# Query projection in one plain fp32 multiply instead of three split passes, with three rotating row buffers

**Trace summary.** How to read it: one execution, slowest core, us unless ns; L and a number is a source line. 1 busy time by engine, 2 the same in 40 slices (tenths; PEclk the granted TensorE clock), 3 DMA queues, 4 the chain that set the end, 5 groups by cost and what they waited for, 6 DMA issues and landing times.

```text
span 250.3 us, 3924 instructions; the slowest of 8 cores (246.7 to 250.3 us)
## 1 busy us (share of the span) xinstructions
PE 233.7 (93%) x1218; PEld 184.9 (74%) x1218; DVE 184.5 (74%) x304; ACT 147.0 (59%) x411; POOL 162.7 (65%) x173
## 2 busy tenths in 40 slices
PE   6399989996898999999899999999999999999995
PEld 4288868874786888888577786777676767688884
DVE  1488889765929887577889899969994387477643
ACT  4368847477277676754576766585558666443220
POOL 1068999956969799832668698589758998322000
PEclk9679999999799999999999999999999999999999
DMA  6999427046000000000999930403999999900001
GB/s 145 196 323 267 124 63 191 0 78 176 0 1 0 3 0 0 3 1 20 265 205 241 230 132 1 152 18 69 141 149 217 222 155 162 185 6 0 3 3 42
DMA packets 8451, 26.22 MB, mean 105 GB/s; under 512 B 1392, under 2 KB 2032, under 8 KB 6768
## 3 DMA queue, kind: packets, MB, share of 16 engines
q0 software_dynamic: 1152, 9.44, 23.1%
q1 hardware_dynamic: 7280, 16.54, 22.8%
HBM read 35.15 MB, written 0.26 MB: 141 GB/s over the span
## 4 chain that ended last, share of the span: by engine, by line
PE 69%; POOL 11%; DMA 6%; DVE 6%; issue 3%; ACT 3%; SPq 1%; DVEq 0%; POOLq 0%; ACTq 0%
PE banks L473 5%; PE banks L479 5%; PE banks L482 5%; PE banks L541 5%; PE banks L733 4%; PE banks L603 4%; PE banks L634 4%; PE banks L565 4%; PE banks L564 4%; PE banks L563 4%; PE banks L600 4%; PE banks L601 4%; DMA work_plain<-in_x 3%; DMA kv_plain<-in_wk 3%; POOL work_plain L1014 3%
## 5 line engine op out<-in xcount | busy, mean ns | idle before, releaser
L1107 POOL TENSOR_TENSOR work<-work_plain,work 128x512 fp32r<-128x512 f32 x48 | 61.5, 1291 | 21.5 <-ACT work L945 20.3
L942 ACT ACTIVATE work_plain<-banks 128x512 f32<-128x512 f32 x48 | 28.9, 602 | 29.5 <-DVE banks L1319 27.3
L1242 DVE TENSOR_REDUCE mx<-banks 128x1 f32<-128x512 f32 (+1 forms) x48 | 31.7, 682 | 8.5 <-PE banks L541 8.4
L473 PE MATMUL banks<-work 128*128 128x512 f32 x108 | 30.6, 404 | 1.2 <-ACT work L814 1.2
L479 PE MATMUL banks<-work 128*128 128x512 f32 x108 | 29.2, 390 | 0.0
L482 PE MATMUL banks<-work 128*128 128x512 f32 x108 | 29.2, 390 | 0.0
L945 ACT ACTIVATE work<-banks 128x512 fp32r<-128x512 f32 x48 | 28.9, 603 | 0.0
L1312 DVE TENSOR_TENSOR banks<-banks,work_plain 128x512 f32<-128x512 f32 x39 | 26.9, 689 | 0.8 <-ACT work_plain L942 0.3
L1050 POOL TENSOR_TENSOR work_plain<-work_plain 128x512 f32<-128x512 f32 x16 | 23.7, 1484 | 3.3 <-ACT work_plain L875 1.5
L875 ACT ACTIVATE work_plain<-banks,rr 128x128 f32<-128x128 f32 x64 | 18.3, 378 | 10.0 <-POOL rr L1041 8.9
L473 PEld LDWEIGHTS banks<-work 128*128 128x128 f32 x108 | 20.3, 194 | 5.0 <-issue 1.4
(11 more groups left out here) (163 smaller groups left out, 540.6 us busy)
## 6 DMA issues: line engine op xcount, KB each, us to landing
kv<-in_wexp POOLq DMA_DIRECT2D x6, 1152.0 KB, 19.1
kv_plain<-in_wq SPq DMA_DIRECT2D x4, 1024.0 KB, 8.6
work_plain<-in_wo SPq DMA_DIRECT2D x4, 1024.0 KB, 10.8
work<-in_wexp POOLq DMA_DIRECT2D x2, 1152.0 KB, 23.1
q_plain<-in_ctxt SPq DMA_DIRECT2D x8, 256.0 KB, 4.0
work_plain<-in_sw SPq DMA_DIRECT2D x1, 1536.0 KB, 28.3
kv_plain<-in_wk SPq DMA_DIRECT2D x4, 256.0 KB, 6.4
kv_plain<-in_wv SPq DMA_DIRECT2D x4, 256.0 KB, 8.9
```

The lines of the kernel that those rows point to most:

```text
L473: pe.matmul(ps, high[:, c], weights[:, 0, c], start=(c == 0), stop=False)
L942: act.activation(p[:, s % RING], ps_s[s % RING], ACT.Exp, scale=SCALE).then_inc(p_done, 1)
L1107: pool.tensor_tensor(pl[:, s % RING], p[:, s % RING], ph[:, s % RING].bitcast(F32), ALU.subtract)\
L1242: dve.tensor_reduce(mx[:, g % 2, heads[0]:heads[1], c:c + 1].rearrange("p h a -> p (h a)"), ps_m[max_bank(j)][:, 0:count * n].rearrange("p ...
```

**Starting point.**

| what | value |
|---|---|
| median of 3 runs | 254.52 us (253.65 to 254.63) |
| the profiled execution's own time / span of its slowest core | 252.35 us / 250.3 us |
| PE / DVE / POOL / ACT busy over the span | 93% / 74% / 65% / 59% |
| PE busy in 20 to 35, 35 to 50, 50 to 65, 65 to 80 us | 13.77, 15.00, 11.38, 13.91 us |
| PE busy in 80 to 95, 95 to 110, 110 to 130 us | 15.00, 15.00, 18.83 us |
| granted PE clock in 50 to 65 and 65 to 80 us | 0.93, 0.95 |
| POOL busy in 20 to 35, 35 to 50, 50 to 65 us | 14.07, 14.32, 9.76 us |
| transposes of one unit after 63.41 us (one of 0.47, seven of 0.21 us) | to 65.38 us |
| PE wait for DVE's split of a turned unit, ending 63.4 us | 2.5 us |
| other PE waits in 20 to 115 us | 1.2 us for ACT (high half), 1.2 us for DVE (normalised x), 1.1 us for DVE (maxima) |

**Reference program.**

```python
xn = layernorm(x)                                   # (2, 512, 512)
q = rope(rms_norm((xn @ Wq.T).reshape(2, 512, 16, 128)))
kv_in = concat([ctx, xn], axis=1)                   # (2, 1536, 512)
k = rope(rms_norm((kv_in @ Wk.T).reshape(2, 1536, 4, 128)))
v = (kv_in @ Wv.T).reshape(2, 1536, 4, 128)
x = x + softmax(q @ k.T / sqrt(128)) @ v @ Wo.T     # each k/v head serves 4 query heads
x = x + ffn(layernorm(x))                           # 8 experts, top 2, and a shared one
```

**Modification.** Query weights are loaded in fp32 into a double buffer (`wqs`) and multiplied as they are, with the core's own transposed rows kept in fp32 (`x_own`), four plain fp32 multiplies per unit. The high and low copies of the query weights, on ACT, DVE and POOL, are gone. The own tile no longer holds a slot, and slots rotate by three over all tiles. The loads of x tile 3 and of the last query weights change places, as do context tile 6 and query weights 2, and the waits ahead of the weight loads are others.

```diff
-SLOT = {i: (2 if i in (OWN, LAST) else i % 2 if i < OWN else (i - 1) % 2) for i in range(KT)}
+SLOTS = 3
+SLOT = {i: i % SLOTS for i in range(KT)}
...
-        wqs = part(4 * W, 2 * W, F32R).rearrange("p (j c d) -> p j c d", j=2, c=DC)
+        wqs = part(4 * W, 2 * W).rearrange("p (j c d) -> p j c d", j=2, c=DC)
...
+        x_own = kv_plain[:, :, KEYS + LAST * P:KEYS + KT * P]
...
                 def load_wq(g):
-                    if g < 2:
-                        for done, pieces in ((w_low, DC),) if g == 0 else ((wv_low[0], DC // 2), (wv_low[1], DC // 2)):
-                            sp.wait_ge(done, pieces)
-                    else:
-                        for done in wq_low:
-                            sp.wait_ge(done, DC // 2 * (g - 1))
-                    sp.dma_start(wraw[g % 2], wq[g]).then_inc(wq_loaded[g % 2], 16)
+                    if g >= 2:
+                        sp.wait_ge(unit_mm, UNIT["q", g - 2] + 1)
+                    sp.dma_start(wqs[:, g % 2], wq[g]).then_inc(wq_loaded[g % 2], 16)
...
                 load_c(5)
+                load_c(6)
                 load_wq(2)
-                load_c(6)
                 load_c(7)
-                load_wq(3)
                 sp.wait_ge(x_turned, 2)
                 sp.dma_start(xring[:, 1], x[:, 3]).then_inc(x_loaded[3], 16)
+                load_wq(3)
...
+                    if kind == "q":
+                        pe.wait_ge(own_copied, 1)
+                        pe.wait_ge(wq_loaded[i % 2], 16 * (i // 2 + 1))
+                        for c in range(DC):
+                            mm = pe.matmul(ps, x_own[:, c], wqs[:, i % 2, c], start=(c == 0), stop=(c == DC - 1))
+                        mm.then_inc(unit_mm, 1)
+                        return
...
                 def high(i):
-                    if i == LAST:
-                        act.wait_ge(unit_mm, UNIT["q", KVH - 1] + 1)
-                    elif BEFORE[i] is not None:
-                        act.wait_ge(unit_mm, UNIT["k", BEFORE[i]] + 1)
-                        act.wait_ge(v_mm, BEFORE[i] + 1)
+                    if i >= SLOTS:
+                        act.wait_ge(unit_mm, UNIT["k", i - SLOTS] + 1)
+                        act.wait_ge(v_mm, i - SLOTS + 1)
...
+                        if i == OWN:
+                            copy(x_own, src).then_inc(own_copied, 1)
...
-                def query_weights_high(g, c):
-                    act.wait_ge(wq_loaded[g % 2], 16 * (g // 2 + 1))
-                    if g:
-                        act.wait_ge(unit_mm, UNIT["q", g - 1] + 1)
-                    copy(wqs[:, 0, c], wraw[g % 2][:, c]).then_inc(w_high, 1)
...
-                def query_weights_low(g, c):
-                    pool.wait_ge(w_high, DC * (2 + g) + c + 1)
-                    pool.tensor_tensor(wqs[:, 1, c], wraw[g % 2][:, c], wqs[:, 0, c].bitcast(F32), ALU.subtract)\
-                        .then_inc(wq_low[1], 1)
```

More of the change, by code:

```diff
@@ L37 @@
 LAST = KT - 1
-SLOT = {i: (2 if i in (OWN, LAST) else i % 2 if i < OWN else (i - 1) % 2) for i in range(KT)}
-BEFORE = {i: max((j for j in range(i) if SLOT[j] == SLOT[i]), default=None) for i in range(KT)}
+SLOTS = 3
+SLOT = {i: i % SLOTS for i in range(KT)}
 PROJ = [
@@ L219, in build @@
         craw = q_plain[:, KVH - 1, :, :].rearrange("p j (c k) -> p j c k", c=DC)
+        x_own = kv_plain[:, :, KEYS + LAST * P:KEYS + KT * P]
+        assert KVH == DC and UNIT["q", KVH - 1] < UNIT["k", LAST]
         wraw = [kv_plain[:, :, k * KEYS + CB * P:(k + 1) * KEYS] for k in (2, 3)]
@@ L319, in build @@
         wv_low = [sem(f"wv_low{j}") for j in range(2)]
-        wq_low = [sem(f"wq_low{j}") for j in range(2)]
         stat_done, mv_done, vare_done, rstd_done = sem("stat_done"), sem("mv_done"), sem("vare_done"), sem("rstd_done")
@@ L324, in build @@
         kn_copied, squared, rms_eps, rms_done = sem("kn_copied"), sem("squared"), sem("rms_eps"), sem("rms_done")
-        direct_done, rot_done = sem("direct_done"), sem("rot_done")
+        direct_done, rot_done, own_copied = sem("direct_done"), sem("rot_done"), sem("own_copied")
         unit_turned, k_high, k_low, v_high, v_low = (
@@ L457, in project @@
                     n = PROJ.index((kind, i))
-                    tile = OWN if kind == "q" else i
-                    weights = {"k": wkv[:, 0], "v": wkv[:, 1], "q": wqs}[kind]
                     if n >= len(ps_p) and first == 0:
@@ L466, in project @@
                             pe.wait_ge(kn_copied, REP * (UNIT[before, j] + 1))
-                    pe.wait_ge(st_high, tile + 1)
-                    if kind == "q" or (kind, i) == ("v", 0):
-                        pe.wait_ge(w_high, DC * (2 if kind == "v" else 3 + i))
                     ps = bank(kind, i)
-                    high, low = st[:, SLOT[tile], 0], st[:, SLOT[tile], 1]
+                    if kind == "q":
[5 more added lines that the diff above has]
+                        return
+                    pe.wait_ge(st_high, i + 1)
+                    if (kind, i) == ("v", 0):
+                        pe.wait_ge(w_high, DC * 2)
+                    weights = wkv[:, 0 if kind == "k" else 1]
+                    high, low = st[:, SLOT[i], 0], st[:, SLOT[i], 1]
                     for c in range(first, last):
@@ L474, in project @@
                     for c in range(first, last):
-                        if kind == "q":
-                            pe.wait_ge(wq_low[c % 2], DC // 2 * i + c // 2 + 1)
-                        elif (kind, i) == ("v", 0):
+                        if (kind, i) == ("v", 0):
                             pe.wait_ge(wv_low[c % 2], c // 2 + 1)
                         pe.matmul(ps, high[:, c], weights[:, 1, c], start=False, stop=False)
-                    pe.wait_ge(st_low, tile + 1)
+                    pe.wait_ge(st_low, i + 1)
                     for c in range(first, last):
@@ L522, in turn_x @@
                         pe.wait_ge(st_low, X_TILES[m - 1] + 1)
+                    if m == 1:
+                        pe.wait_ge(own_copied, 1)
                     for c in range(DC):
@@ L879, in value_high @@
                     act.wait_ge(v_mm, i + 1)
-                    if i == CB:
-                        for done in wq_low:
-                            act.wait_ge(done, DC // 2 * (KVH - 1))
                     copy(vh[:, :, i * P:(i + 1) * P], per_head(bank("v", i))).then_inc(v_high, 1)
@@ L904, in _ @@
                     (value_weights_high, 2), (value_weights_high, 3), (squares, "k", 0), (sines, 0),
[L905 to L918, removed]
@@ L919, in _ @@
-                    (query_weights_high, 3, 1), (normed, "k", 8), (query_weights_high, 3, 2), (high, 10),
-                    (turned_high, "k", 7), (query_weights_high, 3, 3), (normed, "q", 2), (value_high, 8),
+                    (squares, "k", 1), (normed, "k", 0), (high, 2), (normed, "k", 1), (value_high, 0), (high, 3),
+                    (value_high, 1), (high, 4), (squares, "k", 2), (squares, "k", 3), (normed, "k", 2), (sines, 1),
+                    (value_high, 2), (normed, "k", 3), (high, 5), (turned_high, "k", 0), (turned_high, "k", 1),
@@ new lines, in _ @@
+                    (value_high, 3), (squares, "q", 0), (value_high, 4), (normed, "q", 0), (high, 6),
+                    (squares, "k", 4), (sines, 2), (normed, "k", 4), (squares, "k", 5), (value_high, 5), (high, 7),
+                    (squares, "k", 6), (turned_high, "k", 2), (normed, "k", 5), (squares, "k", 7),
+                    (turned_high, "k", 3), (turned_high, "q", 0), (normed, "k", 6), (high, 8), (value_high, 6),
+                    (normed, "k", 7), (squares, "q", 1), (turned_high, "k", 4), (squares, "k", 8), (normed, "q", 1),
@@ L921, in _ @@
+                    (high, 9), (value_high, 7), (turned_high, "k", 5), (squares, "q", 2), (turned_high, "k", 6),
+                    (normed, "k", 8), (high, 10), (turned_high, "k", 7), (normed, "q", 2), (value_high, 8),
                     (squares, "k", 9), (turned_high, "q", 1), (turned_high, "k", 8), (normed, "k", 9),
                     (squares, "q", 3), (high, 11), (squares, "k", 10), (normed, "q", 3), (turned_high, "q", 2),
-                    (normed, "k", 10), (squares, "k", 11), (turned_high, "k", 9), (value_high, 9),
@@ L924, in _ @@
-                    (normed, "k", 11), (turned_high, "q", 3), (value_high, 10), (turned_high, "k", 10),
-                    (turned_high, "k", 11), (value_high, 11),
+                    (normed, "k", 10), (squares, "k", 11), (turned_high, "k", 9), (value_high, 9), (normed, "k", 11),
+                    (turned_high, "q", 3), (value_high, 10), (turned_high, "k", 10), (turned_high, "k", 11),
+                    (value_high, 11),
                 ):
@@ L1078, in _ @@
                     (value_weights_low, 1), (value_weights_low, 3), (rms, "k", 0), (rsqrt, 0), (rms, "k", 1),
[L1079 to L1088, removed]
```

(57 more changed lines are left out.)

**Effect.** Change in run time: -2.4%.

| | kernel before | changed |
|---|---|---|
| median of the runs | 254.43 us (253.65 to 254.63) | 248.37 us (246.95 to 248.68) |
| ratio, 95% interval | | 0.9757 [0.9714, 0.9799] |
| span of the cores in the profiled execution | 246.7 to 250.3 us | 244.3 to 246.5 us |
| stage: first multiply after the first key unit to the first score multiply, by core | 98.4 to 100.9 us, median 99.25 | 95.7 to 97.3 us, median 96.15 |
| from the first score multiply to the end, median core | 134.05 us | 134.1 us |

The kernel is 2.4% faster. In the two traces nearly everything that differs lies in the first stage: on the median core it is 3.1 us shorter, and what follows takes the same time to 0.1 us (one core of the kernel before took 135.9 us for it; more on this at the end).

The account below looks back on a forecast made before the run. TensorE was taken to set the pace from about 15 to 115 us; +2.7 for fp32 and -5.7 for stall, slow stretch and holes gave -3.0, cut to -2.5: 252.0 us, range 249.8 to 254.9.

Parts of the forecast that it names:

- the cost of fp32: Query units on TensorE: four fp32 multiplies take 3.44 us against 2.76 us, +2.7 us over four units.
- none of them sets the pace for long: ScalarE, GpSimd and VectorE: some 10 us of query weight work removed on each, little of it won directly.
- the gain was taken off a median: Whole kernel: a gain of 2.5 us, read from the profile, gave a forecast of 252.0 us.
- the stall behind the load of x: Hole from 60.9 us: TensorE stood 2.5 us for VectorE, which awaited the fourth row tile; expected gone.
- the slow stretch after it: After that hole TensorE's clock fell, slowing transposes and the next four multiplies; 1.5 us expected to go.
- the sum of -3.0 us: All terms together: +2.7 us for fp32 less 5.7 us of stall, slow stretch and filled holes.
- "about half" of the remaining holes: TensorE's other holes in 20 to 80 us, 1.2 + 1.1 + 1.1 us: 1.7 us filled by shorter queues.
- some of the stall would return: Part of the removed stall was expected back at another wait, taking the gain from -3.0 to -2.5 us.

Follow-up runs that it names:

- second measurement: The changed kernel timed again with no edit, on the same chip as its variant, beside the kernel before: 248.1 us, ratio 0.9838 [0.9781, 0.9895].

**Why the prediction was wrong, and what was right in it.**

The forecast was 252.0 us, faster with 0.66; measured were 248.4 us, below its range of 249.8 to 254.9. The direction was right, and so was the cost of fp32. What failed was the step that said of ScalarE, VectorE and GpSimd that none of them sets the pace for long, so that little is won by shortening their lists; and the gain was taken off a median that the profile does not stand for.

**The main cause of the measured outcome** is that the split of the query weights, 16 copies on ScalarE and 16 subtractions on VectorE and GpSimd, is gone, and TensorE no longer waits for these engines: its waits in the first stage fell from 5.0 us (median core) to nothing on five cores and at most 1.0 us on the others. With that work put back into the changed kernel, written to unused space, the first stage went from 96.15 to 99.45 us and the kernel to 1.0027 [0.9962, 1.0092] of the one before: the gain was gone. Second comes the order of the loads: with the fourth tile of x merely loaded ahead of the last query weights, the kernel before had a stage of 97.3 us for 99.25. Added up, -3.3 us for the shorter lists, -1.95 for the load order and +2.6 to +2.9 for fp32 make -2.35 to -2.65, against -3.1 measured between the traces of before and after; the parts were taken in different kernels, and the rest stays open. The third slot brings nothing: with the old slots the stage took 95.9 us.

**Right: fp32 costs TensorE +2.7 us, in full.** A query unit takes 3.44 us in the trace, as computed from one fp32 multiply elsewhere in the kernel. With twelve short passes in its place the stage was 2.6 to 2.9 us shorter. The Trainium skill, "FP8 and Floating Point Precision", section "TensorE Precision Notes", says that true fp32 makes four passes through the array; by that rule a multiply costs four single passes, and the trace comes near it, with 0.86 us against 4 x 0.23 = 0.92.

**Right in the cause, but for one core only: the stall behind the load of x goes (2.5 us), and the slow stretch after it (1.5).** The stall went with the load order alone, on all cores. The 2.5 us were those of the slowest core, though; the others had stalled 0.7 to 1.8 us there. And the clock fell after it on that core alone (0.50 from 63.4 to 65.4 us); on the other seven it was 1.00 all through 55 to 70 us. So the sum of -3.0 us stands for one core, and that it comes so near the median core's -3.1 is chance: the stage of the core that it was read from fell by 3.9 us, from 100.9 to 97.0.

**Wrong, the smaller part, 1.5 us: none of the side engines was said to set the pace for long, so "about half" of the remaining holes would be filled, and some of the stall would return.** The forecast had 2.5 us, the profiled executions differ by 4.0. Nothing returned. On the slowest core of before TensorE waited 6.0 us in the stage, and on the same core of the changed kernel 0.6 us: 5.4 us won, where 2.5 + 1.7 were counted and 0.5 of it taken back. The premise fails in the trace of before itself. There the chain of work that ended last left TensorE from 20.6 to 63.4 us, and 22.8 us of this were GpSimd's, with two subtractions of query weights in it (1.27 and 1.49 us), one on VectorE (0.99) and one copy on ScalarE (0.53); the forecast was read from the end of that stretch, from 53 us on. TensorE was busy all of 35 to 50 us meanwhile, so its holes did not show it. GpSimd was busy over 14 of 15 us in two stretches running, every step behind a subtraction came later by it, and without the subtractions the load of x was requested 6 us earlier. Nor was it GpSimd alone: with the split put back but for GpSimd's eight subtractions, GpSimd was gone from the chain, yet the stage took 98.2 us, and TensorE waited for ScalarE's copies instead. The holes are also larger than the waits show: a multiply is shown for 0.39 us while the next can start after 0.23, so each wait hides some 0.16 us, an estimated 0.6 us for the four of them.

**Wrong, the larger part, 2.1 us: a gain read from one profile was taken off the median of the timed runs.** The profiled executions took 252.35 us before and 248.33 us after, 4.0 us less. But the timed kernel before was at 254.4 us, and the timed changed one at 248.4: the gap of 2.1 us between the timed kernel before and its own profiled execution is not there in the changed kernel. In the second measurement, over twelve executions of the kernel before and four of the changed one, the mean span of the median core went from 247.6 to 245.0 us (-2.6) and that of the slowest core from 250.0 to 246.1 (-3.9). The metric is the slowest of eight cores, and before it lay 2.4 us above the median core, after 1.1. The trace of before shows two ways in which a core comes to be late. Its slowest one had the longest stall, 2.5 us, then multiplied at a lower clock, and needed 100.9 us for the stage, the others 98.4 to 99.5. Its second slowest, core 0 with 249.4 us, had a stage of 99.2 us as the others, but took 135.9 us for what follows, for 134.0 to 134.3 on the other seven. There the clock fell at the start of the attention loop, as the rows of core 0 and core 1 show (start and end, length, busy time and count of PE, PEld, DVE, ACT, POOL, granted clock, DMA share, GB/s):

```profile
120.00:125.00 5.00, 5.00 (x17) 3.95 (x16) 2.06 (x4) 0.91 (x2) 1.14 (x1) 0.70 1.07 198
120.00:125.00 5.00, 4.69 (x20) 3.69 (x20) 3.25 (x7) 2.01 (x5) 2.47 (x2) 1.00 1.04 198
```

This second way does not go with the change. It is on none of the eight cores in the first trace of the changed kernel and on one in the second, on three with the old slots put back into the changed kernel, and on two of the kernel before with only the load order changed. So the first trace of the changed kernel was also lucky. Which of the two spreads the cores in ordinary executions, and by how much, is not shown. And the 6.1 us of the first measurement (254.4 to 248.4) against the 4.1 of the second (252.2 to 248.1) is left open: the changed kernel takes the same in both, 248.4 and 248.1 us, the kernel before does not, and no trace of one of its 254 us executions exists.

**What to carry to other kernels.**

When the engine that sets the pace has holes, follow the chain that ended last back through the whole stage, and not only to the last hole, and look at how full the engines are that feed it in the stretches ahead of the holes. One that is busy 14 of 15 us can pass what is taken off its list on to all that follows, and extra work on the pacing engine can pay for that (here +2.7 us of multiplies, and 5.0 us of waits gone). A small load that a critical step waits for should not be queued behind a large one that is needed later. With several cores and the slowest as the metric, read a forecast's terms from more cores than one, as a stall and a slow stretch of one core are not those of the others, and put the timed runs and the profile's own time side by side before a gain of the one is taken off the other.

**What the runs showed of the hardware that was not expected.**

- A longer stall cost more than its length. On the core of the kernel before whose TensorE had waited 2.5 us, the granted clock was 0.50 for the next 2.0 us, the lower of its two levels (1.2 of 2.4 GHz): each transpose took 0.21 us and the next four multiplies 1.45 us. On core 0, which had waited 1.4 us at the same place, the clock stayed at 1.00, the transposes ran at 0.11 us after the first and the multiplies at 0.94. These are the lines of core 0 in the chain of the kernel before:

```profile
62.07 0.33 PE banks L511
62.40 0.11 PE banks L513
...
63.16 0.94 PE banks L473 x4
```

- The same waits do not always bring the clock down. At the start of the attention loop TensorE waited 0.64 and 0.28 us on core 0 of the kernel before, and its clock was 0.50 from 120 to 123 us; on core 2 of the kernel with only the load order changed it waited 0.64 and 0.29 us at the same place, and the clock stayed at 1.00. The fall cost such a core 1.5 to 1.9 us.
- A 256 KB load issued right behind a 1 MB load on the same queue landed 6.4 to 8.2 us after its issue on the eight cores; put ahead of it, VectorE no longer waited for it.
- The kernel before took 254.4, 252.2 and 251.0 us on three occasions, the changed one 248.4 and 248.1 us on two of them. Whether the better fed kernel is the steadier one is not shown by so few.
